# A four-stage transformer kernel on eight cores: column blocks at the end of linear attention, an earlier value tile, and two weight roundings moved

## The chip, the cores and the metric

The kernel runs on the 8 cores of one Trainium2 chip. The cores work without exchanging data; the metric is the device time in microseconds (us) of the slowest core. Every matrix product is made of three TensorE products of fp32r operands (high by high, high by low, low by high), so that each operand has a rounded high part, made by ScalarE, and a low part, raw minus high, made by VectorE or GpSimd.

## The reference, cut to what matters

```python
x = x + L0_attn(layernorm(x))     # linear attention with decay, 8 heads, chunks of 128
x = x + L0_ffn(layernorm(x))      # 8 experts, all computed, weighted per token
x = x + L1_attn(layernorm(x))     # rms norm, rotary, causal softmax, 16 heads of 16, + its input
x = x + L1_ffn(layernorm(x))      # 16 experts of 176, top 4 out of 2 of 4 groups, + shared part

# end of L0_attn
o = (o - o.mean(-1)) / sqrt(o.var(-1) + 1e-5)      # per head
return (silu(g) * o) @ Wo
# L0_ffn and L1_ffn, with different routing weights w
h = silu(x @ Wg) * (x @ Wu)
out = sum_over_experts(w * (h @ Wd))
```

x is (4, 512, 256) in fp32. Two cores share a sequence: both compute the first attention, the first experts and the keys and values of the second attention for all 512 tokens; queries, second attention and second experts are computed for the core's own 256 tokens (two tiles of 128).

## The kernel before, in words

All five engines have an instruction list of their own, written out by hand in the order of execution; the engines meet through semaphores (`wait_ge`, `then_inc`). No planner reorders anything. TensorE is `PE`, VectorE `DVE`, ScalarE `ACT`, GpSimd `POOL`.

**Linear attention's end** (`linear_attention`, L181). The 512 tokens are two halves f = 0, 1 of two tiles. Per half: squares (ACT), variances (PE), `root(f)` (ACT: Ln, Exp into `rs`), `scaled(f)` (DVE, L427: `y` = `sg` * `rs`), `high(f)` (ACT, L321: `y_hi`), `rest(f)` (DVE, L432: `y_lo`), `projected(f)` (PE, L559: twelve matmuls per half, for each tile i and each block k of 128 channels), and `added(dve, f)` (L457: x += PSUM). `y` has the channels in two blocks k = 0, 1 (KC = 2); an operation over a half covers both blocks, 512 columns, a single block is 256 columns. VectorE's order at the end is scaled(0), gated(1), rest(0), scaled(1), added(0), rest(1). Then VectorE's list goes on in `experts`: statistics of half 0 (`moments(0)`, L702, waiting for `added(0)`), the Newton steps of its root (`roots(0)`, L714, after two ACT steps), `added(dve, 1)`, statistics of half 1, normalising (L722). PE transposes the normalised tiles, multiplies them with the router, and begins the first experts.

**The ring of expert weights** (`WeightStream`, L130). Expert weights come in chunks of 128 rows by 768 columns (gate, up, down). Chunk c of the second experts is CH0 + c. A chunk is loaded by a DMA (SP's queue), rounded by ScalarE (`stream.high`, L164), split by GpSimd (`stream.low`, L170, in 1, 3 or 6 pieces; `high` and `low` count chunks in order), used by TensorE. Eight slots (RING) serve until the second attention ends; chunks CH0 to CH0 + 7 are in them before the second experts begin, and nine more slots (MORE) are loaded when the attention's memory is free (nine DMAs at about 178 us). In the kernel before, all of chunks CH0 to CH0 + 7 are rounded and split ahead of the second experts; chunk CH0 + 6 is rounded in head group t = 2 of the rotary attention (L1215), chunk CH0 + 7 in t = 3 (L1206), and GpSimd splits them (L1123, L1124) after the maxima of the last head group.

**Rotary attention** (`rotary_attention`, L1043). Its TensorE list builds keys, values (four tiles; a tile is two k halves, and the first half begins with the bias), stacked queries, and for each of four head groups t the scores, maxima (DVE, L1324), transposed maxima, exponentials (ACT, L1181) and weighted values. `values(3, (0,))` is the first half of value tile 3: two bias matmuls of 256 columns and three matmuls. Before, it follows the second score of group 0 (L1563). `scores(t, m)` waits for the queries on ACT and DVE (m = 0) and for the maximum of score m - 2.

**Experts** (`experts`, L600). Both expert stages use this function. TensorE: for each chunk c ahead of the routing, gate and up product (`up(c)`, 24 matmuls, n = 512 or 256 columns); then it waits for the routing weights (`wx`), transposes them, spreads them over the channels, and alternates `up(c + ahead)` with `down(c - 1)`. In the second experts n = 256, `ahead` = 9 and DEEP = 4, so the gate and up products of chunks 0 to 9 stand before or around the routing weights, and `up(c)` waits for `gated(c - 4)`. ACT: `routing["scalar"]`, rounding of the first of `early`, the SiLU table, SiLUs 0 to 3, the roundings of the rest of `early`, SiLUs 4 to 8, then the main loop. `early` is `range(RING, 12)`, chunks 8 to 11, in the second experts and empty in the first. DVE: the routing is a chain of some forty small operations (`top_route`, L964, with operations of 512 columns at L1003 to L1010), each waiting for the one before, with `gated(c)` (L751) put between them; its last operation is L769 into `wx`. GpSimd: split of the router, chunks 8 and 9 in 6 pieces each, a wait for `wx` (`routed`), then chunk 10 and on, each in one piece (L1770 to L1778).

## Time and profile before

| | us |
|---|---|
| median of 3 runs (lowest, highest) | 244.9 (244.68, 244.99) |
| the profiled execution | 243.66 |
| its span, first to last instruction, slowest core (6) | 241.6 |
| spans of all cores | 239.2 to 241.6 |

| engine | busy us | share of the span |
|---|---|---|
| PE (matmul) | 223.9 | 93% |
| PEld (weight load, beside PE) | 183.4 | 76% |
| DVE | 157.9 | 65% |
| ACT | 127.1 | 53% |
| POOL | 122.4 | 51% |

The chain that ended last has 76% of the span on PE, 13% on DVE, 4% on ACT. In time the stages are: linear attention to about 42 us, first experts to 118, rotary attention to 178, second experts to the end. A row of a timeline gives the start, the length, the engine, the line of the kernel, the operation, output and inputs with partitions by elements, a count where alike neighbours are merged, and in brackets the idle time ahead of it and what released it. An operation's length includes time in which it is held up after its start; two alike operations can overlap a little in the record.

### The profile page before, as it was taken

Reading aid. Unit: us, or ns where it says so; the run is one execution under the profiler, and the core shown is the slowest. Engines: PE = TensorE matmul, PEld = TensorE weight load, DVE = VectorE, ACT = ScalarE, POOL = GpSimd, SP = SyncE. Lnnn points to the kernel's source line nnn. Section 1 sums busy time; section 2 is a strip of 40 time slices with the busy share of each in tenths; the row PEclk is TensorE's granted clock in tenths of the full one; section 3 lists DMA queues with packets and bytes.
Section 4 is the critical chain, followed back from the end, with each engine's and each line's share of the span. In section 5 each row is a group of like instructions: output and inputs, shape, how many; then the busy total and the mean of one; then the engine's idle time right before and its main releaser. Section 6 shows DMA issues by size and latency. Waiting matters only on the chain.

```text
span 241.6 us, 4558 instructions; the slowest of 8 cores (239.2 to 241.6 us)
## 1 busy us (share of the span) xinstructions
PE 223.9 (93%) x1619; PEld 183.4 (76%) x1624; DVE 157.9 (65%) x431; ACT 127.1 (53%) x254; POOL 122.4 (51%) x146
## 2 busy tenths in 40 slices
PE   7698998799999999999899889998989999999994
PEld 2677866388788888889688645564758999999984
DVE  3779677858675655535876687883385966445582
ACT  2479874233344436436245257858526539666241
POOL 7408780200999536349100368565513569998100
PEclk9799999999999999999999799999999999999999
DMA  6998000692022324240860000000019704660001
GB/s 141 303 332 269 7 3 0 172 290 72 3 65 87 112 67 129 68 113 19 190 203 0 0 0 4 0 4 1 3 31 293 265 0 132 189 172 36 0 3 43
DMA packets 10166, 23.07 MB, mean 95 GB/s; under 512 B 2080, under 2 KB 3616, under 8 KB 10016
## 3 DMA queue, kind: packets, MB, share of 16 engines
q1 hardware_dynamic: 10144, 22.79, 32.0%
q8 instruction: 13, 0.21, 0.3%
q14 instruction: 9, 0.07, 0.1%
HBM read 22.52 MB, written 0.26 MB: 94 GB/s over the span
## 4 chain that ended last, share of the span: by engine, by line
PE 76%; DVE 13%; ACT 4%; DMA 2%; issue 2%; SPq 1%; POOL 0%; DVEq 0%; ACTq 0%
PE psum L77 20%; PE psum L78 18%; PE psum L79 18%; PE psum L1489 3%; PE psum L1527 2%; DMA con<-in_con 2%; PE psum L1513 2%; DVE psum L1324 2%; PE psum L533 2%; PE psum L1516 1%; PE psum L86 1%; ACT a_q_stack L1169 1%; DVE x_st L705 1%; PE psum L843 1%; PE psum L549 1%
## 5 line engine op out<-in xcount | busy, mean ns | idle before, releaser
L170 POOL TENSOR_TENSOR ring_lo<-ring_raw,ring_hi 128x128 fp32r<-128x128 f32 (+2 forms) x101 | 84.7, 870 | 57.6 <-ACT ring_hi L164 27.9
L77 PE MATMUL psum<-x_xT_hi,ring_hi 128*128 128x256 f32 (+1 forms) x166 | 54.4, 328 | 0.0
L78 PE MATMUL psum<-x_xT_lo,ring_hi 128*128 128x256 f32 (+1 forms) x166 | 53.5, 323 | 0.0
L79 PE MATMUL psum<-x_xT_hi,ring_lo 128*128 128x256 f32 (+1 forms) x166 | 53.5, 322 | 0.0
L751 DVE TENSOR_TENSOR x_gat<-psum,x_sil 128x256 f32<-128x256 f32 (+1 forms) x41 | 21.5, 526 | 30.3 <-PE psum L79 29.8
L164 ACT ACTIVATE ring_hi<-ring_raw 128x768 fp32r<-128x768 f32 x41 | 33.6, 842 | 4.5 <-DMA ring_raw<-in_f 4.5
L671 ACT ACTIVATE x_sil<-psum 128x256 f32<-128x256 f32 (+1 forms) x41 | 18.9, 466 | 32.5 <-PE psum L79 32.5
L79 PEld LDWEIGHTS psum<-x_xT_hi,ring_lo 128*128 128x128 f32 x166 | 31.2, 188 | 2.8
L77 PEld LDWEIGHTS psum<-x_xT_hi,ring_hi 128*128 128x128 f32 x166 | 31.2, 188 | 2.7 <-issue 0.2
L78 PEld LDWEIGHTS psum<-x_xT_lo,ring_hi 128*128 128x128 f32 x166 | 31.3, 188 | 2.2
L77 PE MATMUL psum<-ring_hi,x_h_hi 128*128 128x256 f32 x114 | 32.6, 286 | 0.3 <-DVE x_h_lo L775 0.2
L78 PE MATMUL psum<-ring_lo,x_h_hi 128*128 128x256 f32 x114 | 31.9, 280 | 0.0
L79 PE MATMUL psum<-ring_hi,x_h_lo 128*128 128x256 f32 x114 | 31.8, 279 | 0.0
L692 ACT ACTIVATE x_h_hi<-psum 128x256 fp32r<-128x256 f32 (+1 forms) x38 | 18.0, 473 | 13.5 <-DVE psum L785 13.5
L785 DVE TENSOR_TENSOR psum<-psum,x_gat 128x256 f32<-128x256 f32 (+1 forms) x38 | 20.5, 541 | 5.5 <-remote 2.0
L77 PEld LDWEIGHTS psum<-ring_hi,x_h_hi 128*128 128x128 f32 x114 | 21.4, 188 | 1.8 <-DVE x_h_lo L775 0.9
L78 PEld LDWEIGHTS psum<-ring_lo,x_h_hi 128*128 128x128 f32 x114 | 21.4, 188 | 0.5
L775 DVE TENSOR_TENSOR x_h_lo<-psum,x_h_hi 128x256 fp32r<-128x256 f32 (+1 forms) x38 | 20.1, 528 | 2.4 <-ACT x_h_hi L692 2.0
L79 PEld LDWEIGHTS psum<-ring_hi,x_h_lo 128*128 128x128 f32 x114 | 21.4, 188 | 0.0
L1324 DVE CUSTOM_DVE_ANT_0 psum<-psum,conb 128x512 f32<-128x512 f32 (+1 forms) x32 | 17.3, 578 | 4.7 <-PE psum L1489 4.7
L1181 ACT ACTIVATE a_prob<-psum 128x512 f32<-128x512 f32 x24 | 14.2, 597 | 7.6 <-PE psum L1516 7.5
L1489 PE MATMUL psum<-a_k_stack,a_q_stack 128*128 128x512 f32 (+1 forms) x32 | 10.5, 405 | 2.0 <-ACT a_q_stack L1169 1.7
(314 smaller groups left out, 408.5 us busy)
## 6 DMA issues: line engine op xcount, KB each, us to landing
ring_raw<-in_f SPq DMA_DIRECT2D x41, 384.0 KB, 5.2
l_w_raw<-in_w SPq DMA_DIRECT2D x1, 1024.0 KB, 6.6
l_rope<-in_rope SPq DMA_DIRECT2D x1, 836.5 KB, 10.7
con<-in_con SPq DMA_DIRECT2D x1, 528.5 KB, 7.1
x<-in_x SPq DMA_DIRECT2D x2, 256.0 KB, 3.3
a_w_raw<-in_w SPq DMA_DIRECT2D x1, 512.0 KB, 7.0
l_sel_raw<-in_stack SPq DMA_DIRECT2D x1, 512.0 KB, 7.7
l_wo_raw<-in_wo SPq DMA_DIRECT2D x1, 512.0 KB, 9.2
```

Of the source, the lines that this page charges most:

```text
L77: pe.matmul(out, w_hi, x_hi, start=first, stop=False, skip_group_check=True)
L78: pe.matmul(out, w_hi, x_lo, start=False, stop=False, skip_group_check=True)
L79: return pe.matmul(out, w_lo, x_hi, start=False, stop=last, skip_group_check=True)
L164: act.activation(self.of(c).hi[:, :], self.of(c).raw[:, :], ACT.Copy).then_inc(self.s["high"], 1)
L170: last = pool.tensor_tensor(self.of(c).lo[:, part], self.of(c).raw[:, part], self.of(c).hi[:, part].bitcast(f32), ALU.subtract)
L671: act.activation(sil[c % DEEP][:, :], gate_at(c), ACT.Silu).then_inc(s["silu"], 1)
L692: act.activation(h_hi[c % HB][:, :], h_of(c), ACT.Copy).then_inc(s["h_hi"], 1)
L751: dve.tensor_tensor(gat[c % NG][:, :], up_at(c), sil[c % DEEP][:, :], ALU.mult).then_inc(s["gated"], 1)
L775: dve.tensor_tensor(h_lo[c % HB][:, :], h_of(c), h_hi[c % HB][:, :].bitcast(f32), ALU.subtract).then_inc(s["h_lo"], 1)
L785: dve.tensor_tensor(h_of(c), weights, gat[c % NG][:, :], ALU.mult).then_inc(s["scaled"], 1)
L1324: last = dve.tensor_tensor_reduce(score, score, later, 1.0, -BIG, ALU.add, ALU.max, mx[:, slot, h:h + 1])
L1489: last = pe.matmul(out[:, e, :], q_stack[t % 3][:, h, slot * P:(slot + 1) * P], k_stack[t % 3][:, 0:seen], start=(e == 0), stop=True, skip ...
```

## The change

It has four parts.

1. In linear attention `scaled`, `high`, `rest` and `projected` go over the channel blocks k one by one, each with its own wait; `projected` has k as its outer loop and opens the bank's group once. On VectorE `rest(1)` stands ahead of `added(dve, 0)`.
2. In `experts` the roundings of `early[1:]` are interleaved with the SiLUs: SiLU c, then rounding of `early[c]`. For the first experts (`early` empty) the order is as before.
3. Chunks CH0 + 6 and CH0 + 7 are no longer rounded and split during the rotary attention. `early` of the second experts is `range(RING - 2, 12)`, chunks 6 to 11, and GpSimd splits chunks 6, 7, 8, 9 in 6 pieces each after the router's split and ahead of its wait for `wx`.
4. `values(3, (0,))` stands ahead of the first score of head group 0, not behind the second.

```diff
--- before.py
+++ after.py
@@ -319,8 +319,9 @@
             act.activation(rs[:, :, of(f)], lv[:, :, of(f)], ACT.Exp, scale=-0.5).then_inc(s["o_rstd"], 1)
 
         def high(f):
-            act.wait_ge(s["y"], f + 1)
-            act.activation(y_hi[:, :, of(f)], y[:, :, of(f)], ACT.Copy).then_inc(s["y_hi"], 1)
+            for k in range(KC):
+                act.wait_ge(s["y"], KC * f + k + 1)
+                act.activation(y_hi[:, k, of(f)], y[:, k, of(f)], ACT.Copy).then_inc(s["y_hi"], 1)
 
         root(0)
         act.wait_ge(s["o_psum"], NT)
@@ -427,11 +428,13 @@
         def scaled(f):
             dve.wait_ge(s["gated"], f + 1)
             dve.wait_ge(s["o_rstd"], f + 1)
-            dve.tensor_tensor(y[:, :, of(f)], sg[:, :, of(f)], rs[:, :, of(f)], ALU.mult).then_inc(s["y"], 1)
+            for k in range(KC):
+                dve.tensor_tensor(y[:, k, of(f)], sg[:, k, of(f)], rs[:, k, of(f)], ALU.mult).then_inc(s["y"], 1)
 
         def rest(f):
-            dve.wait_ge(s["y_hi"], f + 1)
-            dve.tensor_tensor(y_lo[:, :, of(f)], y[:, :, of(f)], y_hi[:, :, of(f)].bitcast(f32), ALU.subtract).then_inc(s["y_lo"], 1)
+            for k in range(KC):
+                dve.wait_ge(s["y_hi"], KC * f + k + 1)
+                dve.tensor_tensor(y_lo[:, k, of(f)], y[:, k, of(f)], y_hi[:, k, of(f)].bitcast(f32), ALU.subtract).then_inc(s["y_lo"], 1)
 
         masked(0)
         masked(1)
@@ -451,8 +454,8 @@
         gated(1)
         rest(0)
         scaled(1)
+        rest(1)
         added(dve, 0)
-        rest(1)
 
     def added(dve, f):
 
@@ -557,13 +560,13 @@
             last.then_inc(s["var_psum"], 1)
 
         def projected(f):
-            pe.wait_ge(s["y_lo"], f + 1)
             pe.wait_ge(s["wo_lo"], 1)
-            for i in range(CH * f, CH * (f + 1)):
-                for k in range(KC):
+            for k in range(KC):
+                pe.wait_ge(s["y_lo"], KC * f + k + 1)
+                for i in range(CH * f, CH * (f + 1)):
                     tt = slice(i * P, (i + 1) * P)
                     last = mm3(pe, bank(f)[:, (i % CH) * D:(i % CH + 1) * D], y_hi[:, k, tt], y_lo[:, k, tt],
-                               wo.hi[:, k, :], wo.lo[:, k, :], k == 0, k == KC - 1)
+                               wo.hi[:, k, :], wo.lo[:, k, :], k == 0 and i % CH == 0, k == KC - 1)
             last.then_inc(s["wo_psum"], 1)
 
         pe.wait_ge(s["con_in"], 16)
@@ -674,12 +677,10 @@
         for c in early[:1]:
             stream.high(act, first_chunk + c)
         act.preload_act_table_set(SILU_SET)
-        for c in range(DEEP):
+        for c in range(ahead):
             gate(c)
-        for c in early[1:]:
-            stream.high(act, first_chunk + c)
-        for c in range(DEEP, ahead):
-            gate(c)
+            if 1 <= c < len(early):
+                stream.high(act, first_chunk + early[c])
         act.wait_ge(s["wT_psum"], 1)
         act.activation(wT[:, :], bank(7)[0:WR, :].bitcast(bf16)[:, 0:n], ACT.Copy).then_inc(s["wT"], 1)
         for c in range(chunks):
@@ -1119,9 +1120,6 @@
             for c in range(CH0 + NEXT + 2 * t - 2, CH0 + NEXT + 2 * t):
                 stream.low(pool, c, 6)
         low(0)
-        pool.wait_ge(s["parts"], NST * TOPS)
-        stream.low(pool, CH0 + NEXT + 4, 6)
-        stream.low(pool, CH0 + NEXT + 5, 6)
         low(1)
         low(2)
         t, at = PARTS[LAST]
@@ -1202,8 +1200,6 @@
             exps(t, 0)
             if t >= 1:
                 finished_raw(t - 1)
-            if t == LAST:
-                stream.high(act, CH0 + RING - 1)
             exps(t, 1)
             exps(t, 2)
             if t + 2 < NST:
@@ -1211,8 +1207,6 @@
             exps(t, 3)
             if t + 2 < NST:
                 q_stacked(t + 2)
-            elif t < LAST:
-                stream.high(act, CH0 + RING - 2)
             exps(t, 4)
             if t >= 2:
                 finished_hi(t - 2)
@@ -1557,11 +1551,10 @@
         values(2)
         pe.wait_ge(s["rot_lo"], 3)
         queries_stacked(0)
+        values(3, (0,))
         for m in range(NU):
             scores(0, m)
-            if m == 1:
-                values(3, (0,))
-            elif m == 2:
+            if m == 2:
                 keys_stacked(1)
             elif m == 3:
                 values(3, (1,))
@@ -1710,7 +1703,7 @@
                     attention1 = rotary_attention(nc, place, second, x, xo, psum, con, conb, a1, rotary_weights, stream)
             with ExitStack() as place:
                 stream.more(nc, place)
-                experts1 = experts(nc, place, second, "x1", xo, NS, psum, con, conb, stream, CH0, CH1, small[1], E1, top_route, range(RING, 12),
+                experts1 = experts(nc, place, second, "x1", xo, NS, psum, con, conb, stream, CH0, CH1, small[1], E1, top_route, range(RING - 2, 12),
                                    {c - 12: c for c in range(12, CH1)}, 9)
 
         def load_router(sp, layer):
@@ -1771,7 +1764,7 @@
                 pool.wait_ge(stream.s["used"], CH0)
                 attention1["gpsimd"](pool)
                 experts1["gpsimd"](pool)
-                for c in range(CH0 + RING, CH0 + RING + 2):
+                for c in range(CH0 + RING - 2, CH0 + RING + 2):
                     stream.low(pool, c, 6)
                 pool.wait_ge(experts1["routed"], 1)
                 for c in range(CH0 + RING + 2, CH0 + CH1):
```

## Rows read from the trace of the kernel before

**Rows 1.** Spans and granted clock of the cores (core: span, mean clock).

```profile
core 0: 240.9 us, clock 0.998
...
core 6: 241.6 us, clock 0.984
```

**Rows 2.** VectorE timeline, linear attention's end (start, length us, engine, line, operation).

```profile
38.43 0.69 DVE L430 TENSOR_TENSOR a_y<-a_sg,a_rs 128x512 f32<-128x512 f32 x1 [0.98 <-ACT a_rs L319]
39.22 0.69 DVE L461 TENSOR_TENSOR x<-x,psum 128x512 f32<-128x512 f32 x1
39.82 0.69 DVE L434 TENSOR_TENSOR a_y_lo<-a_y,a_y_hi 128x512 fp32r<-128x512 f32 x1
40.43 0.75 DVE L705 BATCH_NORM_STATS2 x_st<-x 128x6 f32<-128x256 f32 x2
...
42.75 0.69 DVE L461 TENSOR_TENSOR x<-x,psum 128x512 f32<-128x512 f32 x1
43.48 0.75 DVE L705 BATCH_NORM_STATS2 x_st<-x 128x6 f32<-128x256 f32 x2
```

**Rows 3.** Timeline of VectorE at the rotated queries, 256 columns.

```profile
130.65 0.42 DVE L1303 TENSOR_TENSOR a_qrot<-a_qa,a_qb 128x256 f32<-128x256 f32 x1
131.00 0.41 DVE L1264 TENSOR_SCALAR a_xhat<-x,a_mv,a_roots 128x256 f32<-128x256 f32 x1
131.56 0.42 DVE L1306 TENSOR_TENSOR a_qrot_lo<-a_qrot,a_qrot_hi 128x256 fp32r<-128x256 f32 x1 [0.16 <-ACT a_qrot_hi L1160]
```

**Rows 4.** Timeline of core 3 at the first scores.

```profile
133.71 0.73 PE L1489 MATMUL psum<-a_k_stack,a_q_stack 128*128 128x512 f32 x2 [0.93 <-ACT a_q_stack L1169]
...
134.86 0.14 DVE L1324 DVE_READ_ACCUMULATOR2_ANT a_mx<- 128x1 f32 x1
...
135.26 0.39 PE L1489 MATMUL psum<-a_k_stack,a_q_stack 128*128 128x512 f32 x1
...
139.35 0.17 DVE L1335 TENSOR_SCALAR l_mparts<-a_mx 128x8 fp32r<-128x8 f32 x1
```

**Rows 5.** Core 6 there: timeline, and stretches (length, busy by engine, clock, DMA, GB/s).

```profile
140.48 0.17 DVE L1335 TENSOR_SCALAR l_mparts<-a_mx 128x8 fp32r<-128x8 f32 x1
...
134.00:136.00 2.00, 2.00 (x8) 1.44 (x8) 1.41 (x4) 0.00 (x0) 0.82 (x1) 0.71 0.00 0
```

**Rows 6.** What TensorE waited for, 161 to 172 us (total, times, longest).

```profile
PE psum L1500 <- DVE a_row_inv L1346: 0.8, 1, 0.8
```

**Rows 7.** Timeline of GpSimd in the second experts.

```profile
185.27 2.56 POOL L170 TENSOR_TENSOR ring_lo<-ring_raw,ring_hi 128x128 fp32r<-128x128 f32 x6 [8.99 <-ACT ring_hi L164]
190.44 3.46 POOL L170 TENSOR_TENSOR ring_lo<-ring_raw,ring_hi 128x128 fp32r<-128x128 f32 x6 [2.61 <-ACT ring_hi L164]
196.10 21.97 POOL L170 TENSOR_TENSOR ring_lo<-ring_raw,ring_hi 128x768 fp32r<-128x768 f32 x12 [2.20 <-DVE x_wx L769]
```

**Rows 8.** Timeline of VectorE in the second routing.

```profile
186.66 0.38 DVE L995 TENSOR_TENSOR x_gless<-x_gless,x_gsame 128x32 f32<-128x32 f32 x1
...
190.34 0.68 DVE L1006 TENSOR_TENSOR x_same<-x_same,e_side 128x512 f32<-128x512 f32 x1
...
191.40 0.92 DVE L1008 TENSOR_TENSOR x_less<-x_less,x_same 128x512 f32<-128x512 f32 x1
...
195.84 0.18 DVE L769 CAST x_wx<-x_rest 128x32 bf16<-128x32 f32 x1
```

**Rows 9.** Timeline of TensorE's weight loads: first of chunk 9, first of chunk 10.

```profile
196.18 0.19 PEld L77 LDWEIGHTS psum<-x_xT_hi,ring_hi 128*128 128x128 f32 x1
...
197.99 0.19 PEld L77 LDWEIGHTS psum<-x_xT_hi,ring_hi 128*128 128x128 f32 x1
```

**Rows 10.** Timeline of ScalarE in the second experts.

```profile
184.35 0.84 ACT L164 ACTIVATE ring_hi<-ring_raw 128x768 fp32r<-128x768 f32 x1
...
186.51 0.66 ACT L671 ACTIVATE x_sil<-psum 128x256 f32<-128x256 f32 x2
```

## The prediction, made before the changed kernel ran

> **What bounds the kernel now.** I read the spans of the cores first, then the chain of waits, then time-ordered views of the four places that the diff touches. TensorE is busy in nearly every slice, so an edit can win only where TensorE waits, and it loses wherever it makes TensorE wait. The slowest core is core 6 at 241.6 us, core 0 has 240.9 [rows 1]; I follow core 6, and core 3 where core 6 is disturbed. The reader is to see four things:
>
> - At the end of linear attention VectorE has a serial chain: product `y`, residual add of half 0, `y_lo`, the statistics of half 0, later the residual add of half 1 and its statistics [rows 2]. TensorE waits for its results there.
> - In front of the rotary scores TensorE stands idle for 0.93 us for the stacked queries [rows 4]. In core 6 alone the granted clock is low right behind it: 0.71 in the stretch 134 to 136 us [rows 5].
> - Where the two ring roundings stood, TensorE waits for ScalarE not at all: the only wait that the view has is on VectorE [rows 6].
> - In front of the second experts GpSimd splits chunk 8, then 9, then waits for the routing weights (`x_wx`), then splits chunk 10 and on with hardly a gap [rows 7]. Chunk 10 ends at about 196.10 + 1.84 = 197.94, and TensorE begins it at 197.99 [rows 9]. That is a slack of 0.05 us: everything that ends ahead of chunk 10's split later than now is paid by TensorE one for one.
>
> **The change part by part.**
>
> *Blocks of columns, order of `rest(1)`.* A step of 512 columns becomes two of 256. At 512 the chain goes `y` 38.43, add 39.22, `y_lo` 39.82, statistics 40.43 [rows 2]. At 256 columns a rotation goes from VectorE (130.65) over ScalarE back to VectorE (131.56), so 0.455 a step; two VectorE operations without a wait between them start 0.35 apart (130.65, 131.00) [rows 3]. New: `y` blocks at 38.43 and 38.78, `y_hi` at 38.89 and 39.24, `y_lo` at 39.34 and 39.69, the add at 40.04. Now the statistics directly follow the add whose result they wait for; the same pair in half 1 is 43.48 - 42.75 = 0.73 apart, while the 0.60 after the add of half 0 was covered by `y_lo` [rows 2]. So the statistics start at 40.77 instead of 40.43: +0.34 us. TensorE does get its blocks of half 1 earlier, but the product isn't waited for: the add of half 1 stands on VectorE behind the statistics of half 0 and the roots that need them, so it moves from 42.75 to 43.09 whatever TensorE does. Nothing on the way to the first experts has slack, and behind it TensorE is dense, so I take +0.34. Bounds: +0.17 (the order alone, both waits covered), +0.45 (four extra operations at a full 0.35 each less the overlap); below nothing only if TensorE's earlier product counted, to -0.3.
>
> In the Trainium skill, "VectorE: DVE Perf Modes", section "The DRAIN you can't avoid", a semaphore after each VectorE operation adds nothing to the start-to-start gap. By that rule this term would be +0.21, as the add would have its 0.60; the trace has 0.73 where the result is waited for [rows 2], and the sum goes by that.
>
> *Half a value tile ahead of the scores.* Five matmuls move from behind the second score (in core 3 the next score starts at 135.26 because of them) into the 0.93 us of idle. The third score then waits for the first maximum, whose read ends at 134.86 + 0.14 = 135.00, so starts at about 135.05: -0.21 [rows 4]. The five matmuls held TensorE from the end of two scores (133.71 + 0.73 = 134.44) to 135.26, 0.82 us, so they fill the idle stretch completely and may push the first score by up to 0.1. I take -0.15; bounds -0.25 and +0.1.
>
> *The clock at that place.* Core 3 begins the scores at 133.71 and reaches `l_mparts` at 139.35; core 6, whose row of the first score is the same word for word, reaches it at 140.48: the low clock cost 1.13 us there [rows 4, 5]. With the idle stretch filled I expect core 6 to keep its clock. The slowest core is then one that started late, core 0, 0.7 us below core 6 [rows 1]: -0.7. Bounds: -1.1 (if late cores are hit as well in the timed runs) and 0 (the stall is moved to 134.4 to 135.0, not abolished).
>
> *Roundings out of the attention, ScalarE and GpSimd.* TensorE waits for neither engine there [rows 6]: 0, bounds -0.3 and 0.
>
> *The same roundings in the second experts.* ScalarE: one rounding lands where that of chunk 8 was, the next behind the first two SiLUs: 186.51 + 0.66 + 0.84 = 188.0 [rows 10]. The later ones stand between SiLUs that wait for TensorE's products, each longer (two products of twelve matmuls) than a rounding. So ScalarE itself costs nothing; if it did, its lateness would be at most one rounding, and would be inside the stall of TensorE worked out below.
>
> GpSimd: it then has four chunks in pieces, 6, 7, 8 and 9, between 185.27 and chunk 10. Undisturbed a chunk takes 2.56 us, but 3.46 when two 512-column operations of VectorE with both inputs in SBUF (L1006 and L1008) ran beside it: 0.45 for each [rows 7, 8]. Chunk 6 ends at 187.83, chunks 7 to 9 take 3 x 2.56 = 7.68 from 188.0: 195.7, plus 0.45 each for L1003, L1004, L1006 and L1008, of which the first two ran in GpSimd's gap: 197.5. TensorE starts chunk 9 at 196.18 now [rows 9], so it would wait 1.3 us there.
>
> VectorE: the routing chain pays too. L1008 took 0.92 beside GpSimd where L1006, started just ahead of GpSimd's first piece, took 0.68: +0.24; L995, of 32 columns, took 0.38, where L769, as small and undisturbed, took 0.18 [rows 8]. Newly met are L1003, L1004 and L1006 (0.24 each by that row, up to a piece of 0.43), L1000 (+0.2) and at the end L1012, L1016, L766, L768 and perhaps the three casts (+0.2 each). Low sum 0.7 + 0.2 + 0.4 = 1.3, high sum 1.3 + 0.2 + 1.2 = 2.7. I take 1.9, near their middle, because a VectorE operation that has just blocked a piece meets the next one near its start. So the weights, now complete at 195.84 + 0.18 = 196.02 [rows 8], come at 197.9; chunk 10 starts then (chunk 9's end, 197.5, is earlier), ends at 199.8, and TensorE begins it 1.9 us late. The 1.3 us before chunk 9 are inside these 1.9, not on top. Afterwards GpSimd needs 1.83 a chunk (21.97 / 12 [rows 7]) and TensorE more, so it never catches up and never loses more: +1.9. Bounds: +0.3 (no piece blocked, chunk 9 at 195.7, weights hardly late) and +2.6.
>
> The Trainium skill, "SBUF — State Buffer", section "Who interferes with whom", says that a VectorE operation with two SBUF inputs and a GpSimd one that reads SBUF exclude each other for the whole instruction, and puts fp32 copies and casts under the same lock. The rows of L1008 and of chunk 9 agree. The rival "full blocking" below has the time by it.
>
> **Sum.** +0.34 - 0.15 - 0.7 + 0 + 1.9 = +1.4 us. The profiled execution took 243.66 (span 241.6 and 2.06 around it), hence 245.1 by its own count. The median of the runs shown is 244.9, 1.24 above that execution; 244.9 + 1.4 = 246.3.
>
> **The rivals.**
>
> *Full blocking* (20%). Each of the heavy operations waits out 0.43 and every small one, casts included, 0.2 or more: weights +2.6, sum +2.1, 247.0. For it: L995 at double time. Against it: L1008 waited only 0.24.
>
> *The low clock stays or comes elsewhere* (15%). TensorE now stands still for about 1 us before chunk 5 or 9 and for 0.6 before the third score, and the stall of 0.93 was enough in one core of eight. Then the -0.7 is missing and up to 1.1 comes on top: +2.1 to +3.2, about 247.5.
>
> *Light meeting* (12%). Pieces and operations pass between one another, the weights come 0.3 to 0.9 late: sum between +0.1 and +0.8, 245.4. For it: the chunk at 185.27 lost nothing [rows 7].
>
> *Faster after all* (7%). One mechanism: the low clock in front of the scores. If in the timed runs the slowest core nearly always loses its 1.13 us there (they lie 1.24 above the profiled one), filling the idle stretch gives 1.13 + 0.15 back, against 0.34 and a weight delay of at most 0.3: 244.9 - 0.6 = 244.3. It decides as soon as the weights and chunk 9 are done by about 196.6 on this clock.
>
> **How the numbers follow.** Forecast 46%, the rivals as given. What tells a change here from none is about 0.2%, 0.5 us. Faster by more than that: 7%. Within it: half of the light meeting, 7%. Slower: the rest, 86%. The likeliest case's own range is 245.5 to 247.1; the range over all is 245.1 to 247.8, which leaves out the faster case, a part of the light one and the worst of the clock.
>
> **What would show it.** In the profile of the changed kernel: VectorE's statistics L705 about 0.3 later against `y`; the third score 0.2 earlier and no core with a low clock from 134 to 138; four split chunks in a row on GpSimd from 185 with several pieces of 0.9 us; L1003, L1004 and L1006 longer than 0.68; from the rounding at 184.35 [rows 10] to the complete `x_wx` 13.6 us instead of 11.7; and TensorE waiting in front of chunks 9 and 10. The prediction is wrong if TensorE goes from chunk 0 to chunk 10 as densely as now, or if the add of half 1 isn't later.

## The result and the profile after

The changed kernel takes 246.07 us (median of 9 runs, 245.39 to 246.50), the kernel before 244.76 us beside it (9 runs). The ratio is 1.0051, with an interval of 1.0031 to 1.0070: about 1.25 us slower. In some executions the cores of a die have a lower granted clock and the time is some per cent longer; they count in the medians and are left out of the ratios.

The profiled execution after took 245.88 us and its slowest core, core 3, has a span of 243.7 us, against 243.66 and 241.6 before. That is 2.2 us more, not 1.25, and the views show why the two differ. First the span of the slowest core after (core: span, mean granted clock), which answers to [rows 1]; core 7 has the same two values:

```profile
core 3: 243.7 us, clock 0.986
```

Next the page's totals after and its line of TensorE's granted clock in 40 slices. TensorE's busy time is as before (224.0 to 223.9); VectorE has 2.1 us more, POOL 0.8. The last line is that of the clock before, for core 6. The low digits of the first slices are in both; the 7 in the middle, at the rotary scores, is gone:

```profile
PE 224.0 (92%) x1624; PEld 183.1 (75%) x1624; DVE 160.0 (66%) x435; ACT 127.7 (52%) x256; POOL 123.2 (51%) x146
...
PEclk9679999999999999999999999999999999999999
...
PEclk9799999999999999999999799999999999999999
```

Linear attention's end after, timeline of VectorE, core 3 (answers to [rows 2]; the columns are those of a timeline):

```profile
39.87 0.76 DVE L432 TENSOR_TENSOR a_y<-a_sg,a_rs 128x256 f32<-128x256 f32 x2 [1.03 <-ACT a_rs L319]
40.78 0.76 DVE L437 TENSOR_TENSOR a_y_lo<-a_y,a_y_hi 128x256 fp32r<-128x256 f32 x2
41.45 0.68 DVE L464 TENSOR_TENSOR x<-x,psum 128x512 f32<-128x512 f32 x1
42.17 0.75 DVE L706 BATCH_NORM_STATS2 x_st<-x 128x6 f32<-128x256 f32 x2
...
44.50 0.69 DVE L464 TENSOR_TENSOR x<-x,psum 128x512 f32<-128x512 f32 x1
```

From the second half's `y` to the statistics it is 2.30 us; before it was 40.43 - 38.43 = 2.00. The statistics start 0.72 behind the add whose result they wait for. Before, `y_lo` lay between these two, and the statistics started 0.61 behind that `y_lo`.

The first scores after, core 3 (answers to [rows 4]):

```profile
135.28 0.28 PE L79 MATMUL psum<-l_w_hi,a_xT_lo 128*128 128x256 f32 x1
135.50 0.73 PE L1483 MATMUL psum<-a_k_stack,a_q_stack 128*128 128x512 f32 x2
136.85 0.50 PE L1483 MATMUL psum<-a_k_stack,a_q_stack 128*128 128x512 f32 x1 [0.61 <-DVE a_mx L1318]
```

The idle 0.93 us ahead of the scores is gone, the third score comes 1.35 behind the first where it was 1.55, and a wait of 0.61 for the first maximum has come in its place.

The second experts after, all of core 3. GpSimd (answers to [rows 7]):

```profile
185.84 12.09 POOL L170 TENSOR_TENSOR ring_lo<-ring_raw,ring_hi 128x128 fp32r<-128x128 f32 x24 [8.98 <-ACT ring_hi L164]
198.49 5.46 POOL L170 TENSOR_TENSOR ring_lo<-ring_raw,ring_hi 128x768 fp32r<-128x768 f32 x3 [0.56 <-DVE x_wx L770]
```

VectorE in the routing (answers to [rows 8]):

```profile
188.70 0.36 DVE L1001 TENSOR_TENSOR x_ms<-x_ms,x_pen 128x32 f32<-128x32 f32 x1
...
189.44 0.97 DVE L1004 TENSOR_TENSOR x_less<-x_ms 128x512 f32<-128x512 f32 x1
190.32 0.95 DVE L1005 TENSOR_TENSOR x_same<-x_ms 128x512 f32<-128x512 f32 x1
...
191.65 0.90 DVE L1007 TENSOR_TENSOR x_same<-x_same,e_side 128x512 f32<-128x512 f32 x1
...
192.92 0.92 DVE L1009 TENSOR_TENSOR x_less<-x_less,x_same 128x512 f32<-128x512 f32 x1
...
194.22 0.67 DVE L1011 TENSOR_REDUCE x_rank<-x_less 128x32 f32<-128x512 f32 x1
...
196.27 0.46 DVE L1017 TENSOR_TENSOR x_w<-x_w,x_tinv 128x32 f32<-128x32 f32 x1
196.76 0.37 DVE L766 CAST x_wx<-x_w 128x32 bf16<-128x32 f32 x1
...
198.23 0.18 DVE L770 CAST x_wx<-x_rest 128x32 bf16<-128x32 f32 x1
```

TensorE's weight loads, first of chunks 5, 9 and 10 (answers to [rows 9]):

```profile
191.84 0.19 PEld L77 LDWEIGHTS psum<-x_xT_hi,ring_hi 128*128 128x128 f32 x1 [0.74 <-issue]
...
197.98 0.19 PEld L77 LDWEIGHTS psum<-x_xT_hi,ring_hi 128*128 128x128 f32 x1 [0.58 <-POOL ring_lo L170]
...
200.36 0.19 PEld L77 LDWEIGHTS psum<-x_xT_hi,ring_hi 128*128 128x128 f32 x1 [0.59 <-POOL ring_lo L170]
```

Here is the loss. GpSimd works 12.09 us without a gap beside the routing. The weights are complete at 198.23 + 0.18 = 198.41, and chunk 10's split begins only then, at 198.49. All four 512-column operations with two SBUF inputs now take 0.90 to 0.97, where before only one did; the reduction, which has one input, keeps its 0.67. TensorE stands still three times: ahead of chunk 5, where it waits for a product of gate and up (`x_gat`) that stands between the held-up operations in VectorE's list, and ahead of chunks 9 and 10, where it waits for GpSimd.

### The account by stretches

To compare executions whose cores start at different times, I measured four stretches of each core's timelines: (A) from VectorE's first `y` to the first statistics of the experts; (B) from `a_qrot_lo` to `l_mparts`, around the first scores; (C) from ScalarE's copy of the logits (`x_lgT`) to the start of the last cast into `x_wx`; (D) from that copy to the start of the last instruction, the issue of the output's transfer. The stretches between the first experts' statistics and B, and between B and C, agree within 0.15 us over all kernels and cores. The ratio is the time to that of the kernel before on the same chip; kernels without one ("none") were timed once or twice only. B is the usual value, and the number of the eight cores that had 8.7 us or more.

| kernel | A | B, late cores | C | D | ratio |
|---|---|---|---|---|---|
| before | 5.06 | 7.79, 1 | 12.89 | 55.8 to 56.1 | |
| after | 5.36 | 7.69, 0 | 14.70 | 57.6 to 57.7 | 1.0051 |
| ring only | 5.06 | 7.78, 4 | 14.69 | 57.5 to 57.7 | 1.0062 |
| no ring | 5.36 | 7.69, 0 | 12.90 | 56.1 to 56.3 | 0.9983 |
| blocks only | 5.36 | 7.79, 2 | 12.89 | 56.1 to 56.3 | none |
| value only | 5.06 | 7.69, 0 | 12.89 | 56.0 to 56.2 | 0.9963 |
| blocks, old order | 5.01 | 7.79, 1 | 12.90 | 56.1 to 56.2 | none |
| order only | 5.78 | 7.79, 3 | 12.90 | 56.0 to 56.1 | none |
| ring, whole pieces | 5.06 | 7.78, 1 | 17.7 to 18.5 | 62.1 to 63.8 | none |
| ring, fills | 5.06 | 7.79, 2 | 11.80 | 55.7 | none |
| value, blocks old order | 5.01 | 7.69, 1 | 12.90 | 56.1 to 56.3 | 0.9959 |
| value, fourth filler | 5.06 | 7.69, 2 | 12.90 | 56.0 to 56.2 | 0.9924 |
| value, identity early | 5.06 | 7.69, 1 | 12.90 | 56.0 to 56.2 | 0.9977 |
| all that helped | 5.01 | 7.69, 0 | 12.89 | 56.1 to 56.3 | 0.9916 |

So the change costs +0.30 in A, -0.10 in B and +1.5 to +1.8 in D, together +1.7 to +2.0 on a core whose clock is the same; 0.5 to 0.8 less shows in the ratio, which fits the missing late cores in B.

### The profile page after: what moved, and what is told of

The parts are those of the page before. It is cut to its first block, busy times and chain, and to the rows that moved or that the text cites. A ratio compares the mean times of both kernels' runs of the same rounds, so it can differ in the third digit from the quotient of the medians.

```text
span 243.7 us, 4568 instructions; the slowest of 8 cores (241.7 to 243.7 us)
## 1 busy us (share of the span) xinstructions
PE 224.0 (92%) x1624; PEld 183.1 (75%) x1624; DVE 160.0 (66%) x435; ACT 127.7 (52%) x256; POOL 123.2 (51%) x146
## 4 chain that ended last, share of the span: by engine, by line
PE 70%; DVE 17%; ACT 4%; issue 3%; DMA 3%; POOL 1%; SPq 1%; DVEq 0%; ACTq 0%
PE psum L77 18%; PE psum L79 16%; PE psum L78 16%; DMA con<-in_con 3%; PE psum L1483 3%; PE psum L1521 2%; DVE psum L1318 2%; PE psum L1507 2%; PE psum L536 2%; PE psum L1510 1%; PE psum L86 1%; DVE x_st L706 1%; PE psum L559 1%; PE psum L476 1%; PE psum L844 1%
## 5 line engine op out<-in xcount | busy, mean ns | idle before, releaser
L86 PE MATMUL psum<-conb 128*128 128x512 bf16 (+1 forms) x38 | 10.1, 377 | 2.2 <-DVE x_st L706 1.5
```

## Experiments

The edits are shown shortened: a line that ends in a comment stands for all the places that the comment names, and lines that only follow from it are left out. Each is set against the kernel before, where nothing else is said.

### The parts taken apart

**Ring only.** The kernel before, with parts 2 and 3 of the change.

```diff
-experts1 = experts(..., range(RING, 12), ...)
+experts1 = experts(..., range(RING - 2, 12), ...)
-                for c in range(CH0 + RING, CH0 + RING + 2):
+                for c in range(CH0 + RING - 2, CH0 + RING + 2):
                     stream.low(pool, c, 6)
```

> The kernel before with the ring part alone: chunks 6 and 7 rounded and split in the second experts, SiLUs and roundings interleaved; attention ends and value tile as before. My theory: all of the loss that matters is here. From the copy of the logits (x_lgT) to the last write of x_wx 14.7 us instead of 12.9, so +1.8 on every core, and about +1.7 us in the time (VectorE's routing waits for the shared port, chunk 10 is split 1.8 late). Rival A (GpSimd's throughput alone): the weights come at most 0.3 late, TensorE waits only for chunk 9. Rival B (the loss of the changed kernel comes from the blocks and the start of the execution): the time is within 0.3 us of before.

Measured: 246.48 us against 245.09, ratio 1.0062 [1.0043, 1.0081], so +1.5 us. The weights come 1.8 us later on every core, and the end 1.5 to 1.8 against the logits. The ratio lies a little above that of the whole change, 1.0051, but the two intervals overlap.

**No ring.** Parts 1 and 4 of the change.

```diff
+            for k in range(KC):        # scaled, high, rest, projected by k
-        added(dve, 0)
         rest(1)
+        added(dve, 0)
+        values(3, (0,))                # ahead of scores(0, 0)
```

> The changed kernel without the ring part: blocks of columns with rest(1) first, and the value tile moved. My theory: +0.30 us from the first product y to the first statistics of the experts, -0.10 us from the rotated queries to the first maxima, nothing else: +0.2 us, within 0.2% of before, or some tenths below it if the low clock ahead of the scores was in the timed runs too. Rival: if the parts interact (the ring part also frees ScalarE and GpSimd in the attention), the stretch of the rotary attention is longer than in the changed kernel by 0.1 us or more.

Measured: 244.53 us, ratio 0.9983 [0.9963, 1.0004]: not to be told from no change. A has the +0.30, B the -0.10, C is as before.

**Blocks only.** Part 1 of the change.

```diff
+            for k in range(KC):        # scaled, high, rest, projected by k
-        added(dve, 0)
         rest(1)
+        added(dve, 0)
```

> Blocks of columns with rest(1) ahead of added(0), alone. My theory: from the first y product to the first statistics 5.36 us instead of 5.06 (+0.30), all later stages as before, so every core ends 0.3 later against its own y. Rival (the finer blocks help TensorE and with it what follows): a gain of 0.1 to 0.4 appears between the statistics and the router's product.

Measured (one execution): 245.12 us, A 5.36 on all cores. Two cores have the low clock among the scores (B 8.83 and 8.89).

**Value only.** Part 4 of the change.

```diff
+        values(3, (0,))
         for m in range(NU):
             scores(0, m)
-            if m == 1:
-                values(3, (0,))
```

> The half value tile ahead of the first score, alone. My theory: from the last rotated queries to the first split of the maxima 7.69 us instead of 7.79, and no core with a low clock between 132 and 140 us. In the time -0.1 us, or down to -0.8 if the low clock there used to hit the slowest core in the timed runs. Rival: the low clock there is chance and comes as often as before; then one core in eight still has about 8.8 us for this stretch.

Measured: 244.02 us, ratio 0.9963 [0.9939, 0.9987]: 0.9 us faster than the kernel before, though B is shorter by only 0.10 on a core that keeps its clock. The rest goes with cores that no longer lose clock there. In the profiled executions without this edit 14 of 56 cores lose 1.0 us or more in B (the seven kernels of the table with 7.78 or 7.79), and in all seven the slowest core is one of them. With the edit it is 4 of 56 cores, and in four of seven executions the slowest core is none of them.

The timed executions say the same in larger numbers. In the profiles a core whose clock was low in one short stretch has a mean granted clock of 0.990 or more, and one that lost clock twice or for longer has 0.986 or less. Counted over the executions of all kernels of the table but those with a fourth filler or whole pieces, 183 of 520 cores (35%) have 0.986 or less without this edit, and 46 of 376 (12%) with it.

### Blocks or order

**Blocks, old order.** Everything by blocks of 256 columns, but the first add stays ahead of the second half's `y_lo`.

```diff
+            for k in range(KC):        # scaled, high, rest, projected by k
         added(dve, 0)
         rest(1)
```

> The blocks of columns, but with the first add of the result (tokens 0 to 511) still ahead of the second half's y_lo. Theory: the +0.30 us that the blocks cost between the first y and the first statistics of the experts (5.06 in the kernel before, 5.36 with the full edit on every core) is the order: with the add behind both y_lo blocks nothing covers VectorE's wait for ScalarE's roundings, and the 256-column blocks by themselves are free. It expects 5.06, within 0.1, here. Rival: the split itself costs it (four instructions of VectorE for two, each with its fixed part and a wait between them), and the order nothing: then 5.36 here. One look; the run's time within 0.3 us of the kernel before, give or take what the clock does before the scores.

**Order only.** No blocks; the second half's `y_lo`, whole, goes ahead of the first add.

```diff
-        added(dve, 0)
         rest(1)
+        added(dve, 0)
```

> The kernel before with one line moved: the second half's whole y_lo (512 columns) ahead of the first add, nothing in blocks. Theory (order): VectorE now waits for the whole 512-column rounding with no cover, about 0.7 us, and the stretch from the first y to the first statistics goes from 5.06 to about 5.7 or 5.8; the blocks then are what brings this back to 5.36. Rival (the blocks cost, the order is free): it stays at 5.06.

Measured: A is 5.01 and 5.78, each on all eight cores. The times, one execution each, are 244.54 and 245.80 us against 244.73; the second has three cores with the low clock in B, and took 246.80 in another execution. Timeline of VectorE with the blocks in the old order, core 3:

```profile
39.00 0.76 DVE L432 TENSOR_TENSOR a_y<-a_sg,a_rs 128x256 f32<-128x256 f32 x2 [1.03 <-ACT a_rs L319]
39.67 0.68 DVE L464 TENSOR_TENSOR x<-x,psum 128x512 f32<-128x512 f32 x1
40.27 0.75 DVE L437 TENSOR_TENSOR a_y_lo<-a_y,a_y_hi 128x256 fp32r<-128x256 f32 x2
40.94 0.74 DVE L708 BATCH_NORM_STATS2 x_st<-x 128x6 f32<-128x256 f32 x2
```

And with the order alone:

```profile
38.83 0.69 DVE L430 TENSOR_TENSOR a_y<-a_sg,a_rs 128x512 f32<-128x512 f32 x1 [0.98 <-ACT a_rs L319]
40.22 0.69 DVE L434 TENSOR_TENSOR a_y_lo<-a_y,a_y_hi 128x512 fp32r<-128x512 f32 x1 [0.70 <-ACT a_y_hi L323]
40.83 0.68 DVE L461 TENSOR_TENSOR x<-x,psum 128x512 f32<-128x512 f32 x1
41.54 0.75 DVE L705 BATCH_NORM_STATS2 x_st<-x 128x6 f32<-128x256 f32 x2
```

The order costs 0.72: VectorE stands 0.70 for ScalarE's rounding of 512 columns. In the kernel before, the add lay in just that hole. The blocks shorten the hole and give 0.42 back; in the old order they gain 0.05. The second half of the tokens isn't hurried by any of it, because its add waits on VectorE behind the first half's statistics and roots. An operation that waits for the result of the one just ahead starts 0.71 to 0.72 behind it here (the add and the statistics), and one that needs nothing of it 0.60 (the add and `y_lo` in the blocks' old order). The Trainium skill, "VectorE: DVE Perf Modes", section "The DRAIN you can't avoid", says that a semaphore behind each VectorE operation costs nothing extra; for an operation that needs the last result the two rows differ, and the measurement decides.

### Why the weights are late

**Whole pieces.** Ring only, with the four chunks split by GpSimd in one instruction each (the edit against ring only).

```diff
                 for c in range(CH0 + RING - 2, CH0 + RING + 2):
-                    stream.low(pool, c, 6)
+                    stream.low(pool, c)
```

> The ring part of the change alone, but GpSimd makes the low parts of chunks 6 to 9 each in one instruction of 768 columns and not in six of 128. Each takes 1.8 us undisturbed and 2.56 us beside VectorE in the kernel before, so all four 7.3 to 10.2 us in place of 12.1. Theory (one at a time: an operation of VectorE with two SBUF inputs waits until the piece of GpSimd in progress ends): the second experts' weights are no earlier than with pieces, from the last logits to the last cast of the weights 14.7 us or more, up to 19 if every one of six such operations meets a new piece, and single short operations of VectorE show 1 to 2.5 us. Rival (both share a bandwidth): what counts is how long GpSimd is busy beside VectorE, so 14.2 to 14.5 us, and short operations stay under 0.6 us.

Measured: 251.77 us in the profiled execution and 252.64 in another, against 244.73; C 17.7 to 18.5. GpSimd now needs only 7.2 us for the four, less than the 12.1 in pieces, and yet VectorE loses more. Its timeline, core 3:

```profile
184.00 1.52 DVE L990 TENSOR_TENSOR x_gless<-x_gmax 128x32 f32<-128x32 f32 x1
...
186.53 1.69 DVE L996 TENSOR_SCALAR x_pen<-x_gm 128x8 f32<-128x8 f32 x1
188.26 1.75 DVE L997 TENSOR_TENSOR x_ms<-x_sc,x_gm 128x32 f32<-128x32 f32 x1
...
191.79 0.42 DVE L749 TENSOR_TENSOR x_gat<-psum,x_sil 128x256 f32<-128x256 f32 x1
```

GpSimd beside it:

```profile
183.63 1.84 POOL L170 TENSOR_TENSOR ring_lo<-ring_raw,ring_hi 128x768 fp32r<-128x768 f32 x1 [8.99 <-ACT ring_hi L164]
186.33 5.38 POOL L170 TENSOR_TENSOR ring_lo<-ring_raw,ring_hi 128x768 fp32r<-128x768 f32 x3 [0.86 <-ACT ring_hi L164]
```

What TensorE waited for there, 176 to 200 us (total, times, longest):

```profile
PE psum L77 <- DVE x_gat L749: 4.8, 1, 4.8
```

Operations of 8 and 32 columns, 0.17 to 0.19 us long otherwise, take 1.5 to 1.75: each waits until GpSimd's piece in progress has ended, and then gets through one at a time. Shared bandwidth is out: it would have shortened C with GpSimd's time. Behind the blocked chain stands `x_gat`, and TensorE waited 4.8 us for it. The time holds one more loss, which C doesn't show: at the end of that wait or behind it the granted clock fell to 0.50 on all eight cores, between 190.7 and 193.4 us. The Trainium skill, "SBUF — State Buffer", section "Who interferes with whom", has it so: an exclusive port pair, held for a whole instruction. The trace agrees, with lengths of 1.52 to 1.75 against pieces of 1.79.

**Fills.** Ring only, with the low parts of chunks 6 to 9 filled with zeros by GpSimd. The fills read nothing. The result lacks what these low parts would add; TensorE's work and ScalarE's roundings are those of ring only (the edit against ring only).

```diff
-                    stream.low(pool, c, 6)
+                    pool.wait_ge(stream.s["high"], c + 1)
+                    for i in range(6):
+                        last = pool.memset(stream.of(c).lo[:, i * WN // 6:(i + 1) * WN // 6].bitcast(f32), 0.0)
+                    last.then_inc(stream.s["low"], 1)
```

> The ring part alone, with the low parts of chunks 6 to 9 filled with zeros by GpSimd (24 fills of 128 columns, which read nothing) and not computed, so the low parts of these chunks are left out of the products. Undisturbed fills take 0.27 us for 256 columns elsewhere in the kernel before, so the 24 take some 4 us and not 12. Theory (VectorE waits for GpSimd's reads of SBUF): from the last logits to the last cast of the weights 12.9 us, as in the kernel before, and the operations of VectorE that lie beside the fills keep the durations of before (0.68 at L1004 of the changed kernel, 0.68 at L1007). Rival (any access of GpSimd to SBUF holds VectorE up): the operations that lie beside fills are longer by the same share as beside the splits (0.29 of 0.68), which over 4 us in place of 12 gives about 13.5 us.

Measured (one execution): 244.53 us, C 11.80 on all cores. GpSimd at its second and third chunk, core 3:

```profile
186.57 0.94 POOL L1768 MEMSET ring_lo<- 128x128 f32 x6 [1.78 <-ACT ring_hi L164]
187.66 0.94 POOL L1768 MEMSET ring_lo<- 128x128 f32 x6 [0.15 <-ACT ring_hi L164]
```

VectorE beside them:

```profile
186.46 0.68 DVE L1001 TENSOR_TENSOR x_less<-x_ms 128x512 f32<-128x512 f32 x1
...
188.12 0.68 DVE L1004 TENSOR_TENSOR x_same<-x_same,e_side 128x512 f32<-128x512 f32 x1
```

Fills beside them lengthen the two-input operations by nothing, so it is GpSimd's reading that blocks these. And ScalarE's roundings, which this kernel keeps, are not what makes the weights late. The Trainium skill, "SBUF — State Buffer", section "Who interferes with whom", says that a VectorE operation with two SBUF inputs contends with a GpSimd one that reads SBUF, and not with one that only writes it; the 0.68 beside the fills agrees. Both theories missed the number, though, since both took the 12.89 of before as the undisturbed time. It isn't: 12.89 - 11.80 = 1.09 us of it were waits for the 12 pieces that the kernel before already had there. The change doubles the pieces to 24 and the waits go to 14.70 - 11.80 = 2.90. And taking the old 1.09 away is worth little: D, 55.8 to 56.1 us before, is 55.7, as TensorE is busy until chunk 9 anyway.

### A faster kernel

**Value part, blocks in the old order.** The two diffs above together.

> The value tile's half ahead of the scores, and the blocks of columns with the first add still ahead of the second half's y_lo; the ring as before. Theory: the stretch from the first y to the first statistics 5.00 (5.06 in the kernel before), from the queries' rest to the first weighted keys 7.69 on all eight cores, from the last logits to the weights 12.89, and so 0.1 us by the value part and 0.05 by the blocks off every core, and the 1.1 us of a low clock before the scores off one core in three: the slowest core 0.6 to 1.1 us earlier, a ratio of 0.9955 to 0.9980. Rival: the blocks move the moment at which the first experts begin and bring a late core elsewhere, or the slowest core is set by how late its first y is (34.5 to 37.7 us) and by nothing behind it: then 0.998 to 1.000.

Measured: 243.90 us against 244.69, ratio 0.9959 [0.9943, 0.9975]. The ratio is as the first theory said, but one core (B 8.73) has the low clock in spite of the filled stretch. Its TensorE at the third score, and a stretch behind it (length; busy time of PE, PEld, DVE, ACT, POOL; clock; share of the DMA engines; GB/s):

```profile
135.18 0.68 PE L1492 MATMUL psum<-a_k_stack,a_q_stack 128*128 128x512 f32 x1 [0.61 <-DVE a_mx L1327]
...
135.40:137.40 2.00, 2.00 (x7) 1.61 (x6) 1.35 (x5) 0.65 (x1) 0.00 (x0) 0.50 0.00 0
```

The clock fell 0.2 us behind the start of the third score, which had waited 0.61 us for the first maximum. In all four such cores with the value part it falls there, 0.07 to 0.25 us behind that start. The edit took one wait of 0.93 away and made one of 0.61.

**A fourth filler at the start.** In all kernels so far the first `y` comes between 34.5 and 37.7 us. Once the value tile is moved, the slowest core is the one with the latest `y` in three of the five profiled executions with three fillers (after, no ring, value only), and one that lost clock in B in the other two. TensorE at the start, core 3 after:

```profile
8.95 1.97 PE L476 MATMUL psum<-con,a_xhat 128*128 128x128 f32 x8 [2.87 <-DMA con<-in_con]
...
11.91 0.41 PE L78 MATMUL psum<-a_xT_lo,a_w_hi 128*128 128x256 f32 x1
```

Its stretches there, with the same columns as above:

```profile
8.00:11.00 3.00, 2.05 (x10) 2.06 (x11) 1.63 (x6) 1.49 (x3) 1.26 (x1) 0.54 1.06 327
11.00:14.50 3.50, 3.50 (x17) 3.43 (x17) 2.17 (x6) 1.45 (x4) 2.03 (x3) 0.50 0.99 327
```

TensorE waited 2.87 us for the identity matrix, and then ran at or near a granted clock of 0.5, 1.2 GHz, until 14.5 us. The edit, beside the value part:

```diff
-        keep_clock(pe, bank(7), at[0][:, 0, :], at[0][:, 0:4, :], 3)
+        keep_clock(pe, bank(7), at[0][:, 0, :], at[0][:, 0:4, :], 4)
```

> The value part alone, with a fourth filler product ahead of the first transposes, where TensorE waits 1.7 to 3.5 us for the identity matrix (ready at 8.5 to 9.9 us). Theory: the cores whose first transposes and low-rank products run at 1.2 GHz (128x256 products of 0.41 us in place of 0.28) do so because TensorE was idle just ahead; a filler of about 1 us ends at 7.5 to 8 us, leaves fewer cores at the low clock there, and the first y comes at 34.5 to 36.3 us and not at 34.5 to 37.7: the slowest core 0.3 to 0.8 us earlier than with the value part alone, a ratio of 0.992 to 0.996. Rival: the clock there comes from what other cores and the start do, or the lateness from the input transfers alone; then as many late cores as before, 0.996 to 0.997.

Measured (four executions): 243.09 us against 244.69, ratio 0.9924 [0.9900, 0.9948]. The same place in core 3:

```profile
8.84 1.32 PE L473 MATMUL psum<-con,a_xhat 128*128 128x128 f32 x8 [1.81 <-DMA con<-in_con]
...
11.19 0.28 PE L78 MATMUL psum<-a_xT_lo,a_w_hi 128*128 128x256 f32 x1
```

And its stretches:

```profile
8.00:11.00 3.00, 1.76 (x13) 1.37 (x13) 2.52 (x9) 2.25 (x4) 1.14 (x1) 1.00 1.04 341
11.00:14.50 3.50, 3.34 (x22) 2.94 (x23) 3.11 (x8) 1.29 (x4) 2.08 (x4) 1.00 0.98 294
```

The first `y` is at 34.8 to 35.5 us on all cores, against 34.8 to 36.8 with the value part alone.

**The identity matrix early.** Value part; ScalarE issues the transfer first thing and rounds the first half of x ahead of the weights, and VectorE's low part of that half moves up too.

```diff
-        sp.dma_start(con[:, 0:P], dram["con"][:, 0:P]).then_inc(s["ident_in"], 16)
...
     def scalar(act):
+        act.dma_start(con[:, 0:P], dram["con"][:, 0:P]).then_inc(s["ident_in"], 16)
```

> The value part alone, with the identity matrix's transfer issued by ScalarE at its start and not as SyncE's fourth, and ScalarE's rounding of the first half of x ahead of that of the weights. Theory: the transposes then start when x is normalised, at 7.4 to 8.0 us and not at 8.5 to 9.9, the wait of TensorE falls from 1.7 to 3.5 us to about 0.6 to 1.2, and the low-rank product starts at 9.9 in place of 10.7 to 12.5. The first y comes 0.5 to 2 us earlier, and the slowest core 0.6 to 1.5: a ratio of 0.990 to 0.994. Rival: the weights' roundings (GpSimd's last at 12.9 us) or the gates' chain on VectorE and ScalarE set the start, and the first y stays where it is on the early cores; then only the late cores gain, 0.994 to 0.997. Rival on the other side: the earlier transfer makes x or the weights later; 0.997 or more.

Measured: 244.04 us, ratio 0.9977 [0.9958, 0.9996]: no better than the value part alone. The transposes start at 7.8 to 9.3 us in place of 8.0 to 8.9, so the wait did go from the matrix to x, which was there late on five cores (first statistics at 4.85 to 5.51 us; with the value part alone two cores are at 4.97 and 5.08). Seven of eight cores had a clock below 1 in the stretch 8 to 14.5 us. Whether the early transfer made x late, one profile can't say.

**All that helped.** Value part, blocks in the old order, fourth filler.

> What helped, together: the value tile's half ahead of the scores, the blocks of columns with the first add ahead of the second half's y_lo, and the fourth filler; the ring as before. Theory: 5.01 from the first y to the first statistics, 7.69 before the keys with here and there a core at 8.8, 12.89 ahead of the weights, the first y at 34.7 to 35.6 us on all cores; 0.05 us under the fourth filler with the value part alone (ratio 0.9924), so 0.990 to 0.9945 of the kernel before. Rival: the narrow first y of that run was the chance of one execution; then the late cores are back (a first y at 36 us or more on two cores of eight) and the ratio is 0.995 to 0.997.

Measured: 243.12 us against 244.85, ratio 0.9916 [0.9885, 0.9947]. Spans and clocks, whole or nearly whole on all cores:

```profile
core 0: 240.9 us, clock 1.000
...
core 7: 240.7 us, clock 1.000
```

The filler's effect isn't the chance of one execution: in 12 profiled executions with three fillers 65 of 96 cores have a clock of 0.74 or less in the stretch 8 to 14.5 us, in two with four fillers none of 16; and in the nine timed executions with four fillers no core of 72 has a mean granted clock under 0.99. Why the filler does it isn't shown: the wait behind it is shorter as a rule, but core 4 of this kernel waited 2.29 us and kept its clock, and core 5 with the value part alone waited 1.26 and lost it. This kernel and the one with the fourth filler alone can't be told apart; both beat the kernel before by about 0.8%, and, by the quotient of the ratios, the changed one by about 1.3%.

## Why the prediction came out, step by step

- *Sum and time.* Forecast +1.4 us and 246.3; measured +1.25 and 246.07. The likeliest case came, and "full blocking", "light meeting" and "faster after all" did not: VectorE does wait until GpSimd's instruction has ended, but only 2.90 - 1.09 us of such waits are new. The forecast's +1.4 lies within the interval of the measured +1.25 (0.76 to 1.71), and part of the fit is luck: the ring term was 0.1 to 0.4 too high, and the clock term rested on one core.
- *Blocks of columns.* +0.34, measured +0.30. But a bound in it was wrong: "+0.17 (the order alone, both waits covered)". The order alone is +0.72, as it takes the cover off VectorE's wait for the rounding; the blocks are what repairs most of it. I had worked the sum from the steps and not asked what each of the two edits does by itself.
- *Value tile.* -0.15, measured -0.10. The first score starts no later than before (2.15 us behind `a_qrot_lo` in both), and the third 0.20 earlier, as forecast. But what stands behind the third score follows 0.34 us later where it was 0.23, on every core whose clock held, and so 0.10 of the 0.20 is lost.
- *The clock at the scores.* The term -0.7 rests on "with the idle stretch filled I expect core 6 to keep its clock". It holds in the profile after, but the step is too strong: with the edit 4 of 56 cores still fell, each right behind the new wait of 0.61, the bound that the prediction names as "the stall is moved to 134.4 to 135.0, not abolished". A single profiled execution with one core of eight hit could not give the price in the median. The condition of "faster after all", that the slowest core nearly always loses its 1.13 us there, held in the profiles (seven of seven); the gain was eaten by the weights. The value part's whole gain of 0.9 us, less the 0.10, is near the term, but its interval (0.3 to 1.5 us) is wide. Which execution has its slowest core where is also why the two profiled ones differ by 2.2 us: the first `y` of the slowest core is at 36.81 after and was at 35.37 before, 1.4 later, with a clock of 0.50 to 0.54 at the start, which no edit of the change touches.
- *Roundings out of the attention.* 0, and the stretches from `l_mparts` to the logits agree within 0.1 over all kernels.
- *Ring part.* Weights 1.9 late, measured 1.81. The sizes inside, in core 3 after against core 6 before: three more 512-column operations met pieces and took +0.22 to +0.29 each, where 0.24 to 0.43 was forecast; L1001, L1017, two casts and the subtraction between them +0.17 to +0.28 each. These eight make 0.77 + 1.04 = 1.81, the whole delay; no other was held up more than before. GpSimd's end at 12.1 us after its start, where 12.2 was forecast. TensorE starts chunk 9 1.23 us later against the logits (forecast 1.3), of which about 0.6 fell ahead of chunk 5, a place I had named only as one of two; and chunk 10 1.80 later (forecast 1.9). Two readings inside were off without moving the sum: a chunk's two products are twelve matmuls together at 256 columns, not twelve each, (197.98 - 0.58 - 191.84) / 4 = 1.4 us a chunk in the rows after, which is still longer than a rounding of 0.84; and "light meeting" adds up to between -0.2 and +0.4 with its own terms, not to +0.1 to +0.8.
- *What failed in it.* "It never catches up and never loses more: +1.9." On two of eight cores it catches up by 0.27 at once. Before, TensorE stood still once more there behind chunk 10's first half, as its weight loads show (core 6 before):

```profile
199.67 0.19 PEld L77 LDWEIGHTS psum<-ring_hi,x_h_hi 128*128 128x128 f32 x1 [0.21 <-DVE x_h_lo L775]
```

  After, `x_h_lo` is ready by then, since the new waits came ahead of it, and the row has no wait. From chunk 10 to the end it took 239.07 - 197.99 = 41.08 us before (core 6) and 241.17 - 200.36 = 40.81 after (core 3). Before, only cores 0 and 6 had that wait; the others took 40.8 to 40.9 from chunk 10 to the end. So the term was worth 1.5 to 1.8. The sum's 0.15 us above the measured value is too little to be put down to any one term.

## What to carry to other kernels

When work is moved to an idle engine, ask not only whether the engine is idle, but also whose operands it holds up: GpSimd's splits ran in its free time and held up a chain of small VectorE operations on which everything waited. If two such streams must overlap, keep GpSimd's instructions short: four whole ones cost the routing chain 5.9 to 6.7 us, 24 small ones 2.9. Before the order of two operations is changed, look what the first one was covering. And look at all cores and at several executions for the stretches in which the slowest core differs: here they were the scores and the first 15 us, and half a value tile moved in the one and one filler product in the other gave 0.8%, while the change as a whole lost 0.5%.

## What I had not expected of the hardware

- A reading GpSimd instruction also holds up VectorE's small one-input operations: `TENSOR_SCALAR` of 8 columns took 0.36 beside pieces and 1.69 beside a whole chunk (0.17 beside fills), casts to bf16 0.37 in place of 0.18. Reductions (0.67) and operations with an input in PSUM (0.42) kept their times in every run.
- GpSimd lost nothing in the whole-piece kernel (1.79 a chunk, against 1.83 in the kernel before); it was VectorE that waited every time. In short pieces GpSimd lost too: 0.50 a piece over the 24, where six in a row took 2.56, 0.43 each.
- The granted clock at the scores fell in 14 of 56 cores behind a wait of 0.93 us and in 4 of 56 behind one of 0.61, while the other cores, with the same rows up to there, kept theirs. What decides it on a core stays open; no run took it apart.
